# 32-bit floats in the counting of tokens per expert

### What does this kernel compute?

```python
def reference(x, S_n, W_Q, hh_b, gn_weight, gn_bias, Wr, br, W1, W2, Ws1, Ws2):  # x: 2 x 1024 x 256
    xn = _layernorm(x, axis=-1)
    s = group_norm_rows(tanh(relu(rope_rotate(xn @ W_Q)) + hh_b))   # then swapaxes(-2, -1).reshape
    ...
    # g = silu(ffn(xn)); the ffn is a mixture of 32 experts (E), 6 of them per token (K):
    def _route(xf, Wr, br):
        sc = sigmoid(xf @ Wr.T + br)
        # 4 of 8 groups of experts by the sum of their two best, then the 6 best experts of those
        ...
        w = take_along_axis(sc, idx, axis=1)
        return idx, w / (w.sum(-1, keepdims=True) + 1e-20) * 2.5
    def step(acc, ew):
        w1, w2, g = ew
        return acc + g[:, None] * (square(relu(xf @ w1.T)) @ w2.T), None
    acc, _ = scan(step, zeros_like(xf), (W1, W2, gate.T))
    shared = square(relu(xn @ Ws1.T)) @ Ws2.T
    return x + s * silu(shared + acc)
```

### What was edited?

The marks `selm`, the counts `ntf`, the two triangles and the matrix of ones that the counting multiplies are 32-bit floats. The triangles are read where the constants lie, so the two f16 copies by ScalarE are gone, and with them TensorE's wait for the second `consts_ready`. `ntf` and `ones` lie in the memory of `dest` and `eq`, which are written later. The f16 `ones16` stays for the router and for `experts`.

```diff
-        tri16 = sb("tri16", [P, P], F16)
-        incl16 = sb("incl16", [E, E], F16)
+        tri = cst[:, P:2 * P]
+        up_to = cst[0:E, 3 * P + NT:3 * P + NT + E]
...
-        selm = sb("selm", [P, NR, E], F16)
+        selm = sb("selm", [P, NR, E])
...
-        ntf = sb("ntf", [E, P], F16)
...
+        ntf = dest[0:E, 0:P // E, :].rearrange("p j e -> p (j e)")
...
+        ones = eq[:, 1, 0:P // E, :].rearrange("p k e -> p (k e)")
...
-            nc.scalar.activation(tri16[:, :], cst[:, P:2 * P], ACT.Copy)
-            nc.scalar.activation(incl16[:, :], cst[0:E, 3 * P + NT:3 * P + NT + E], ACT.Copy)
...
-                nc.tensor.matmul(prefix[:, n0 * E:n1 * E], tri16[:, :], selm[:, n0:n1, :].rearrange("p j e -> p (j e)"),
+                nc.tensor.matmul(prefix[:, n0 * E:n1 * E], tri, selm[:, n0:n1, :].rearrange("p j e -> p (j e)"),
                                  start=True, stop=False, skip_group_check=True)
                 for i in range(n1 - 1):
                     first = max(i + 1, n0)
-                    mm = nc.tensor.matmul(prefix[:, first * E:n1 * E], ones16[:, :],
+                    mm = nc.tensor.matmul(prefix[:, first * E:n1 * E], ones,
                                           selm[:, i, :].unsqueeze(1).broadcast_to([P, n1 - first, E]),
                                           start=False, stop=(i == n1 - 2), skip_group_check=True)
...
-                    mm = nc.tensor.matmul(flat_q[0:E, 0:1], selm[:, i, :], ones16[:, 0:1], start=(i == 0), stop=(i == NR - 1))
+                    mm = nc.tensor.matmul(flat_q[0:E, 0:1], selm[:, i, :], ones[:, 0:1], start=(i == 0), stop=(i == NR - 1))
...
-                nc.tensor.matmul(flat_q[:, P:P + E], ntf[:, :], tri16[0:E, 0:E], start=True, stop=True, skip_group_check=True)
-                nc.tensor.matmul(flat_q[0:E, 2 * P:2 * P + 1], incl16[:, :], ntf[:, 0:1], start=True, stop=True,
+                nc.tensor.matmul(flat_q[:, P:P + E], ntf, tri[0:E, 0:E], start=True, stop=True, skip_group_check=True)
+                nc.tensor.matmul(flat_q[0:E, 2 * P:2 * P + 1], up_to, ntf[:, 0:1], start=True, stop=True,
...
-                    pe.wait_ge(consts_ready, 2)
...
+            nc.vector.memset(ones, 1.0)
...
-            nc.vector.tensor_copy(ntf[:, :], cnt[:, :].broadcast_to([E, P])).then_inc(nt_ready, 1)
+            nc.vector.tensor_copy(ntf, cnt[:, :].broadcast_to([E, P])).then_inc(nt_ready, 1)
```

### What does the profiler show before the change?

One profiled execution on the slowest core, in us unless ns is written; L12 is line 12 of the kernel. 1 busy time (PEld: TensorE's weight loads), 2 busy tenths in 40 slices (PEclk: granted clock), 3 DMA queues, 4 the chain that ended last, 5 costly groups with the idle time before them and its releaser, 6 DMA issues.

```text
span 381.6 us, 7824 instructions
## 1 busy us (share of the span) xinstructions
PE 306.7 (80%) x2534; PEld 232.1 (61%) x2534; DVE 270.6 (71%) x634; ACT 240.5 (63%) x383; POOL 220.3 (58%) x232
## 2 busy tenths in 40 slices
PE   0476696799997888789896898889797996899962
PEld 0344554467776766568574686766474784687841
DVE  4688879998973295637576674448856785698866
ACT  4878699655576675667586776795746543444432
POOL 1976879874876566445664646600274765566750
PEclk9996699899998999989999999999998999699998
DMA  7942042354683256344744646434696664567732
GB/s 260 400 147 89 9 151 100 82 166 112 190 306 111 88 175 210 128 153 142 208 135 126 223 135 209 141 113 139 178 339 208 185 192 127 144 167 206 205 108 83
DMA packets 38760, 62.86 MB, mean 165 GB/s; under 512 B 5026, under 2 KB 26690, under 8 KB 38722
## 3 DMA queue, kind: packets, MB, share of 16 engines
q1 hardware_dynamic: 31474, 42.57, 34.9%
q0 software_dynamic: 7248, 19.80, 18.1%
HBM read 46.66 MB, written 15.70 MB: 163 GB/s over the span
## 4 chain that ended last, share of the span: by engine, by line
PE 33%; DVE 26%; DVEq 9%; issue 8%; ACT 8%; another core or an unknown queue 6%; DMA 4%; ACTq 3%; POOL 2%; SPq 0%
DVE xs L1288 5%; DVEq L1290 4%; ACTq L696 3%; PE rot L913 3%; DVE hf L1264 3%; PE hp L936 3%; PE bp L897 3%; DVE hlo L1271 2%; PE hp L951 2%; ACT xgt L707 2%; PE hp L949 2%; PE hp L950 2%; PE rot L966 2%; PE rot L964 2%
## 5 line engine op out<-in xcount | busy, mean ns | idle before, releaser
L611 POOL DMA_INDIRECT xgt<-xtab,ids x91 | 92.6, 1017 | 62.7 <-PE rot L913 39.6
L621 POOL DMA_INDIRECT wst<-ytab,slot x60 | 62.4, 1040 | 62.1 <-DMA ytab<-wst 25.3
L692 ACT ACTIVATE hf<-hf 128x512 f32<-128x512 f32 (+1 forms) x80 | 49.9, 623 | 72.0 <-DVE hf L1264 56.9
L1005 PE MATMUL dp<-wt,hhi 128*128 128x256 f16 x204 | 56.3, 276 | 6.3 <-ACT xs L727 2.8
L1281 DVE COPY wst<-rot 128x512 f32<-128x512 f32 (+1 forms) x35 | 23.7, 679 | 50.1 <-PE rot L966 33.4
L1007 PE MATMUL dp<-wt,hlo 128*128 128x256 f16 x204 | 56.3, 276 | 0.9 <-issue 0.9
L1008 PE MATMUL dp<-wt,hhi 128*128 128x256 f16 x204 | 56.3, 276 | 0.9 <-issue 0.9
L697 ACT ACTIVATE hhi<-hf 128x512 f16<-128x512 f32 (+1 forms) x80 | 49.9, 624 | 5.7
L949 PE MATMUL hp<-xh,wt 128*128 128x512 f16 (+1 forms) x148 | 51.6, 349 | 1.6 <-issue 1.0
L951 PE MATMUL hp<-xh,wt 128*128 128x512 f16 (+1 forms) x148 | 51.2, 346 | 1.1 <-issue 1.1
L950 PE MATMUL hp<-xh,wt 128*128 128x512 f16 (+1 forms) x148 | 51.5, 348 | 0.6 <-issue 0.6
(11 more groups left out here) (174 smaller groups left out, 706.6 us busy)
## 6 DMA issues: line engine op xcount, KB each, us to landing
gate_bc<-gtab SPq DMA_DIRECT2D x48, 256.0 KB
ytab<-wst SPq DMA_DIRECT2D x45, 256.0 KB
wst<-in_wts SPq DMA_DIRECT2D x17, 512.0 KB, 5.3
xs<-in_x SPq DMA_DIRECT2D x4, 512.0 KB, 5.3
xgt<-in_x SPq DMA_DIRECT2D x4, 512.0 KB, 6.5
out<-xgt SPq DMA_DIRECT2D x16, 128.0 KB
xtab<-xn SPq DMA_DIRECT2D x3, 512.0 KB, 3.1
xgt<-xtab,ids POOLq DMA_INDIRECT x91
```

Of the source, the lines that this page charges most:

```text
L611: nc.gpsimd.indirect_dma_start(xg[:, a % XRING, :], None, xtab, bass.IndirectOffsetOnAxis(ids[:, a:a + 1], 0))\
L621: nc.gpsimd.indirect_dma_start(yk[:, n % KRING, :], None, ytab, bass.IndirectOffsetOnAxis(slot[:, n // K, n % K:n % K + 1], 0))\
L1005: nc.tensor.matmul(o, hhi[:, k % HRING, hcols], hi, start=(e == 0 and q % 2 == 0), stop=False, skip_group_check=True)
```

### How fast was the old version?

| | before |
|---|---|
| median of 3 runs | 382.51 us (380.96 to 383.15) |
| profiled execution, its own time | 383.36 us |
| span of its trace | 381.6 us |
| mean granted TensorE clock | 0.951 |
| TensorE busy | 306.7 us (80%) |
| VectorE busy | 270.6 us (71%) |
| ScalarE busy | 240.5 us (63%) |
| GpSimd busy | 220.3 us (58%) |

### What was predicted before the run?

It took a chain from VectorE to TensorE and back to bound the counting: +1.7, +1.0 and +0.8 us delay the counts about 3.5 us; less a third, +2.4 us on 382.51 gives 384.9 us, range 382.4 to 387.2.

### What happened to the run time?

The edit cost 0.54% of the run time.

| | before | after |
|---|---|---|
| median | 382.51 us (380.32 to 385.38, 15 runs) | 385.68 us (383.02 to 387.07, 15 runs) |
| ratio, 95% interval | 1 | 1.0054 (1.0028 to 1.0081) |
| span of the trace | 381.6 us | 384.8 us |
| mean granted TensorE clock | 0.951 | 0.948 |
| TensorE busy | 306.7 us | 312.7 us |

The kernel became slower by about half a per cent. The ratio puts it at 2.1 us (0.0054 x 382.5; 1.1 to 3.1 us by the interval), the two medians at 3.2 us.

A forecast was written before the change was run, and what follows sets the result against it.

The forecast's parts named there:

- The main cause: Counting between VectorE and TensorE: 32-bit matmul operands bring VectorE its counts about 3.5 us later.
- The last batch four times as long: Last prefix batch on TensorE, from 51.83 us: 0.58 us becomes 2.3 us (+1.7), the factor four being a guess.
- The count four times as long: Ten narrow count matmuls after the last prefix batch: 0.34 us becomes 1.4 us (+1.0).
- 0.8 us more from the early batches: Second prefix batch adds some 1.5 us; the 0.68 us idle before the last count swallows part, leaving +0.8 us.
- The rival in which more work brings the full clock earlier: More TensorE work at 41 to 48 us, ratio two: delay under 1 us, lost later, 382.3 us; no separate chance.
- A third lost on the way to the end: After the counts, waits for weights and gathers swallow a third of the 3.5 us delay, leaving +2.4 us.
- Bases hidden, copies worth nothing: Later small bases products hide behind gate work; removing two ScalarE copies near the start, before a VectorE wait, gains nothing.
- The delay of 1.2 us that the prediction gives for a factor of two: If 32-bit products cost twice instead of four times, VectorE gets its counts 1.2 us later.

### Why was the prediction right in its time and wrong in two of its steps?

The forecast was slower, 384.9 us, +2.4 us. Measured: 385.68 us against 382.51 us, ratio 1.0054 (1.0028 to 1.0081), which is +2.1 us by the ratio (+3.2 us by the medians).

**The main cause, right.** TensorE counts the tokens of each expert from marks of 0 and 1, first in three prefix batches (how many earlier tokens chose an expert), then in the count of all. In 32-bit floats these products keep TensorE longer between the last marks and the counts, and everything that routes tokens waits for the counts. From the start of the last prefix batch to the counts in VectorE it is 3.08 us instead of 1.02 us. With all storage left 32-bit and only the products reading 16 bits of each number, the kernel took 383.32 us beside 383.27 us of before (ratio 1.000, 0.9969 to 1.0032): the products are the whole cost as far as these runs can tell, which is 0.3% or 1.2 us either way beside a cost of 2.1 us.

**The last batch four times as long, right in size, but a guess.** The factor of four was called a guess. Forecast +1.7 us, measured 2.25 - 0.58 = +1.67 us. The trace shows two instructions for each product, and each takes 0.11 us. With three more rounds of the last batch's products, but with 32 moving columns in place of up to 128, a round of 20 instructions still took 2.15 us, and the weight loader was busy without a gap. So it is the weight loads, not the columns that move. The view by source line shows them, before and after (lengths: shortest, median, longest, in ns):

```profile
L870 PEld LDWEIGHTS rot<-selm,ones x15: 98/98/152, 41.4 to 52.3; 128*128 128x128 f16 x15
```

```profile
L869 PEld LDWEIGHTS rot<-selm,eq x30: 192/192/333, 41.9 to 53.9; 128*128 128x128 f32 x30
```

The Trainium skill, "TensorE: Matmul & The Clock Gate", section "LDWEIGHTS (loading the stationary operand)", gives a weight load about its number of columns divided by 1.2, in ns, from which the estimate for 128 columns is 107 ns. The trace agrees: 0.11 us lie between two 32-bit instructions. The section "Weight-path perf modes — Fast Weight Load (FWL) and DoubleRow" of the same page of the Trainium skill says that the fast load applies to weights of 128 columns unless they are 32-bit floats. The trace agrees here too: the 16-bit batch needs 0.58 us for its 10 loads.

**The count four times as long, wrong.** Ten small products sum the marks of each expert over the tiles. Forecast +1.0 us, measured 0.73 - 0.34 = +0.39 us. Their weights have only 32 columns, and an instruction took 0.037 us in 32 bits and 0.034 us in 16: only the doubled number of instructions costs, so the factor is two. The prediction carried one factor to two shapes.

**0.8 us more from the early batches, neither seen nor excluded.** The forecast was that the second batch adds 1.5 us and that 0.68 us of idle time ahead of the last batch swallows part of it. The early batches did end later, at 44.96 us against 43.57 us, by 1.39 us. But the last batch began at 51.87 us against 51.83 us. The idle time took 0.68 us of the 1.39, and the clock gave back 0.67 us (the matmuls between took 6.91 us in place of 7.58 us): the granted clock rose from 0.50 to 1.00 at 47.5 us (47.2 us before), so that matmuls of 256 columns that were pushed behind the rise came 0.11 us apart where they had been 0.21 us apart. The sum left that out. The rival in which more work brings the full clock earlier did not come about: it came at 46.1 to 47.4 us in the three kernels with early products in 16 bits, and at 47.1 to 49.0 us in the five with early ones in 32.

How thin this cushion is was measured: with the early batches in 32 bits done three times and everything later in 16 bits the kernel took 389.11 us, ratio 1.0168. With the early ones alone in 32 bits it took 383.97 us, ratio 1.0012 (0.9978 to 1.0046), which leaves them anything from -0.8 to +1.8 us, and with the late ones alone 384.80 us, ratio 1.0029 (0.9999 to 1.0059). That the late ones have the larger share is read from the traces; the times do not prove it. The trace of the change also hides a share of the early ones: the last marks were ready 2.15 us earlier than before, and TensorE, still behind, could not use that.

**A third lost on the way to the end, wrong.** The prediction let later waits for weights and gathers swallow a third of the delay. Some 2.1 us of delay in the counts came out as 2.1 us by the ratio. A larger dose shows it better: with the last batch done three times more the counts came 7.75 us later than in the changed kernel and the time rose by 7.9 us, with some 2 us of doubt either way, where a loss of a third would give 5.2 us. The chain runs on from the counts to the list of tokens for each slot (`ids`), and in all these traces that list follows the counts by 38.7 to 40.4 us:

| kernel | counts at | list at | between | ratio to before |
|---|---|---|---|---|
| before | 52.85 us | 92.45 us | 39.6 us | 1 |
| after | 54.95 us | 94.86 us | 39.9 us | 1.0054 |
| all products in 16 bits | 51.80 us | 91.40 us | 39.6 us | 1.000 |
| late products alone in 32 bits | 55.35 us | 94.60 us | 39.3 us | 1.0029 |
| early products alone in 32 bits | 53.47 us | 93.72 us | 40.3 us | 1.0012 |
| early ones in 32 bits, three times | 57.07 us | 97.43 us | 40.4 us | 1.0168 |
| after, last batch three times more | 62.70 us | 101.41 us | 38.7 us | 1.0261 |
| after, three rounds more with 32 moving columns | 65.07 us | 104.61 us | 39.5 us | 1.0312 |

**Bases hidden, copies worth nothing, right.** The bases are two small sums over experts behind the counts. VectorE went from its gate work to them at 60.43 us without idle time. ScalarE lost two copies near the start, but its next work still waited for VectorE, 0.80 us against 0.59 us before.

So a delay taken as 3.5 us and cut to 2.4 us met one of 2.1 us that was not cut. It was too long by 0.6 us from the count and 0.8 us from the early batches, and the third taken off made up for that: the sum came out this well by luck. The delay of 1.2 us that the prediction gives for a factor of two does not follow from its terms either: the last batch and the count add 0.58 + 0.34 = 0.92 us, and some 0.5 us from the second batch would fit into the 0.68 us of idle time.

### What carries over to other kernels?

Small 32-bit products between two engines that wait for each other cost by their weight loads here (2.15 us with 32 moving columns, 2.25 us with up to 128): ask how many instructions and how many weight columns there are before you ask how many columns move. Where marks must be kept as 32-bit floats and are 0, 1 or small whole numbers, a 16-bit view of their high halves gives the products back their speed (383.32 against 383.27 us here). And before a share of a delay is written off as slack, follow its chain to the next result that all else needs, here 38.7 to 40.4 us from counts to list in every variant.

### What did the runs show of the hardware that was not expected?

- A 32-bit product is two load and matmul pairs (2564 matmul instructions against 2534, for 30 products), and at 128 weight columns each takes 0.11 us at the full clock, with 32 or with 128 moving columns alike.
- The clock can fall without idle time: in the rounds with 32 moving columns the granted clock fell from 1.00 (2.4 GHz) to 0.50 (1.2 GHz) at about 57.4 us and stayed there past 66 us, with TensorE busy for 5.00 of 5.00 us from 59 to 64 us. With full-width rounds in the same place it stayed at 1.00 up to 72 us. That is one trace each, so that the narrow products are the cause is not shown.
- bfloat16 operands read at every second 16-bit place ran at the pace of dense f16 ones: last batch 0.59 us against 0.58 us.
- The same VectorE step took 0.29 us or 1.09 to 1.29 us; it was long where GpSimd's `wt<-wst,wt` ran beside it. Why was not tested.
